# Products of a tile of zeros on TensorE, in the stretches in which it has nothing to do

## The edit

A tile of zeros in bfloat16 is added, 124 x 248, and a helper `keep` that gives TensorE products of that tile with the bfloat16 identity, one for every 0.107 us of its argument, without any wait. They write a PSUM bank that is not read in that block. Calls of it stand at the head of TensorE's instructions in the blocks, ahead of their first wait or as the only TensorE work of the block, and in two places behind a wait for other engines; in the attention blocks also at the end.

```diff
+        self.still = self.sb("nothing_bf16", [P, 2 * P], BF16)
...
+    def keep(self, pe, us, bank=7):
+
+        for _ in range(int(us / 0.107)):
+            pe.matmul(self.bank(bank)[0:P, 0:2 * P], self.identb[:, :], self.still[:, :], start=True, stop=True)
...
 def norm(...)
+        if by_tile:
+            idle = 0.7 + 0.3 * nt + (0.1 * nt if gamma is not None else 0) + (0.1 * nt if beta is not None else 0)
+        else:
+            idle = 5.3 if center else 1.5 + 0.27 * nt
...
+            @block.tensor
+            def _(pe):
+                self.keep(pe, idle)
+
             if turned is not None or parts is not None:
...
 softmax_attention
                     if i == 1:
+                        self.keep(pe, 0.6, 5)
                         make_values()
...
+                self.keep(pe, 1.2, 0)
...
 causal_product
                 unturn(self.seqs - 1)
+                self.keep(pe, 1.2, 0)
...
-    def softmax_block(self, x, groups, width, before=None, after=None, cleared=None):
+    def softmax_block(self, x, groups, width, before=None, after=None, cleared=None, idle=0.0):
 
         with self.block() as block:
+            @block.tensor
+            def _(pe):
+                self.keep(pe, idle)
...
 route
-
+                self.keep(pe, 4.3 + 0.26 * nt)
                 pe.wait_ge(s["normed"], 2)
...
-        self.softmax_block(sc3, self.nt, WIN, cleared=self.windows)
+        self.softmax_block(sc3, self.nt, WIN, cleared=self.windows, idle=1.2)
...
+                self.keep(pe, 3.4)
                 pe.wait_ge(s["mask_ready"], 1)
...
 phase_tables
+            @block.tensor
+            def _(pe):
+                pe.wait_ge(s["first_part"], 1)
+                self.keep(pe, 4.0)
...
 memory
+            @block.tensor
+            def _(pe):
+                pe.wait_ge(s["copied_d"], 4)
+                self.keep(pe, 11.8)
...
-        self.softmax_block(self.GL2, self.nt, 2, after=combine)
+        self.softmax_block(self.GL2, self.nt, 2, after=combine, idle=6.0)
...
-        self.softmax_block(self.GL.rearrange("p t (n e) -> p (t n) e", e=NE), NT * NH, NE, after=mix)
+        self.softmax_block(self.GL.rearrange("p t (n e) -> p (t n) e", e=NE), NT * NH, NE, after=mix, idle=6.8)
...
-        self.softmax_block(self.GL2b, NT, NH, after=out)
+        self.softmax_block(self.GL2b, NT, NH, after=out, idle=3.0)
...
 inner_layer
+                self.keep(pe, 2.1)
                 pe.wait_ge(s["exp_ready"], 1)
...
 last_part
+            @block.tensor
+            def _(pe):
+                self.keep(pe, 10.2)
...
+            @block.tensor
+            def _(pe):
+                self.keep(pe, 3.0)
...
+            dve.memset(t.still[:, :], 0.0).then_inc(s["step_dve"], 1)
```

More of the change, by code:

```diff
@@ L1737, in _ @@
                 link(dve.tensor_tensor(self.H, self.H, self.A, ALU.add))
+            @block.tensor
+            def _(pe):
+                self.keep(pe, 1.5)
             @block.gpsimd
@@ L1755, in add_residuals @@
         with self.block() as block:
+            @block.tensor
+            def _(pe):
+                self.keep(pe, 0.7)
             @block.vector
@@ L1830, in _ @@
             def _(pe):
+                self.keep(pe, 0.9)
                 pe.wait_ge(s["mask_ready"], 1)
@@ L1850, in _ @@
                 sp.wait_ge(self.arrived, 16 * 9)
+            @block.tensor
+            def _(pe):
+                self.keep(pe, 1.2)
             @block.gpsimd
@@ L2208, in product_keys, with _ @@
         with self.block() as block:
+            @block.tensor
+            def _(pe):
+                self.keep(pe, 5.2)
             @block.gpsimd
@@ L2575, in own_sequence, with _ @@
         with t.block() as block:
+            @block.tensor
+            def _(pe):
+                t.keep(pe, 0.9)
             @block.sync
```

## What the kernel has to compute

```python
h = tok(x)                       # softmax over 9 neighbours, tanh scores
h = h + relu_attention(layernorm(h))
h = h + gelu_mixture(layernorm(h))          # 8 experts, top 2, and a shared one
h = h + phase_memory(layernorm(h))          # causal sums with cos/sin phases, gates, norm
h = h + expert_heads(layernorm(h))          # 4 heads x 4 experts, causal softmax
h = h + softmax_attention(layernorm(h))
h = h + product_keys(layernorm(h))          # top-16 pairs of keys, tables, 8 heads
h = h + inner_transformer(layernorm(h))     # 4 layers of linear attention and a gelu MLP
return h + rope_attention_and_mixture(layernorm(h))
```

## Where the time went without the edit

| | before |
|---|---|
| median of 3 runs | 1992.85 us (1990.98 to 1994.98) |
| profiled execution | 1989.72 us |
| span of its slowest core (core 4) | 1988.1 us |
| spans of the other cores | 1981.7 to 1987.2 us |
| TensorE products busy | 1483.6 us, 75% of the span |
| VectorE busy | 1107.5 us, 56% |
| ScalarE busy | 762.5 us, 38% |
| mean granted TensorE clock of the cores | 0.822 to 0.830 |

### One profiled run, no edit

How to read it: one execution, slowest core, us unless ns; L and a number is a source line. 1 busy time by engine, 2 the same in 40 slices (tenths; PEclk the granted TensorE clock), 3 DMA queues, 4 the chain that set the end, 5 groups by cost and what they waited for, 6 DMA issues and landing times. The chain is left out here.

```text
span 1988.1 us, 29395 instructions; the slowest of 8 cores (1981.7 to 1988.1 us)
## 1 busy us (share of the span) xinstructions
PE 1483.6 (75%) x6999; PEld 978.4 (49%) x6999; DVE 1107.5 (56%) x3666; ACT 762.5 (38%) x1503; POOL 124.1 (6%) x367
## 2 busy tenths in 40 slices
PE   2669864678864699993629988998998997555475
PEld 1345453345453466663316665665665664333243
DVE  3635435635434344434478857965974885333434
ACT  2315531324541233331316645654653663232232
POOL 1110010110000100000020100000000000000100
PEclk9769875778876699995759999998998999666677
DMA  5200000000000500000001021021002003000000
GB/s 141 69 1 1 1 0 1 0 1 1 1 0 0 178 1 1 1 1 0 1 1 32 1 102 32 1 101 32 1 14 103 16 0 140 20 11 10 0 1 3
DMA packets 14428, 50.80 MB, mean 26 GB/s; under 512 B 2344, under 2 KB 7208, under 8 KB 12360
## 3 DMA queue, kind: packets, MB, share of 16 engines
q1 hardware_dynamic: 14280, 49.22, 8.1%
HBM read 43.02 MB, written 0.10 MB: 22 GB/s over the span
## 5 line engine op out<-in xcount | busy, mean ns | idle before, releaser
L2149 PE MATMUL psum<-hidden,tables 128*128 128x372 f32 x1024 | 402.6, 476 | 2.0 <-DVE hidden L2189 2.0
L2159 ACT ACTIVATE hidden<-psum 128x372 f32<-128x372 f32 x512 | 245.3, 481 | 168.8 <-PE psum L2133 153.2
L2133 PE MATMUL psum<-score_parts,pair_of_keys 128*128 128x372 f32 x512 | 307.9, 605 | 0.0
L2189 DVE SCALAR_TENSOR_TENSOR hidden<-psum,hidden 128x372 f32<-128x372 f32 x512 | 269.9, 540 | 58.9 <-ACT hidden L2159 54.2
L2149 PEld LDWEIGHTS psum<-hidden,tables 128*128 128x128 f32 x1024 | 182.9, 189 | 65.6 <-issue 5.8
L522 PE MATMUL psum<-weights_shared,xn_of_part 124*64 124x124 f32 x171 | 44.1, 411 | 149.8 <-DVE xn_of_part L465 83.8
L2133 PEld LDWEIGHTS psum<-score_parts,pair_of_keys 128*128 128x128 f32 x512 | 96.7, 189 | 59.5
L1589 DVE TENSOR_TENSOR expert_hidden<-expert_hidden,psum 128x372 f32<-128x372 f32 x144 | 75.8, 543 | 61.7 <-ACT expert_hidden L1572 61.3
L397 ACT ACT_TABLE_LOAD x48 | 61.6, 1283 | 125.2 <-PEq L388 125.2
L522 PEld LDWEIGHTS psum<-weights_shared,xn_of_part 124*64 124x64 f32 x171 | 26.3, 156 | 163.7 <-issue 161.0
L1572 ACT ACTIVATE expert_hidden<-psum,weights_sequences 128x372 f32<-128x372 f32 x144 | 77.9, 570 | 55.0 <-PE psum L1525 54.8
(11 more groups left out here) (498 smaller groups left out, 2759.9 us busy)
## 6 DMA issues: line engine op xcount, KB each, us to landing
tables<-in_tables SPq DMA_DIRECT2D x10, 2048.0 KB, 13.2
windows<-in_x SPq DMA_DIRECT2D x12, 504.0 KB
score_parts<-score_parts SPq DMA_DIRECT2D x64, 93.0 KB, 2.2
key_head_weights<-in_head_weights SPq DMA_DIRECT2D x10, 288.0 KB, 13.2
layer_weights<-in_layers SPq DMA_DIRECT2D x5, 480.0 KB, 3.5
tables<-in_pack_late SPq DMA_DIRECT2D x1, 1872.0 KB, 7.5
weights_own<-in_pack_own SPq DMA_DIRECT2D x1, 1692.0 KB, 13.4
weights_heads<-in_pack_heads SPq DMA_DIRECT2D x1, 1352.0 KB, 7.6
```

Source lines behind the costliest of these rows:

```text
L2133: pe.matmul(Z(n), self.PICK[:, 128 * (c % 8):128 * (c % 8) + 128], self.SPLIT[:, u, c // 8, 0:width(u)], start=True, stop=True).then_inc(s ...
L2149: pe.matmul(KV(u), self.TABLES[u // 2][:, 128 * c:128 * c + 128], PK(m), start=(c == 0), stop=(c == NC - 1)).then_inc(s["pv_ready"], 1)
L2159: act.activation(E(n), Z(n), ACT.Exp).then_inc(s["exp_ready"], 1)
L2189: dve.scalar_tensor_tensor(PK(n), Z(n), 0.0, E(n), ALU.is_gt, ALU.mult).then_inc(s["picked"], 1)
```

## Forecast, written ahead of the run

The prediction took a chain passing from engine to engine as the bound: VectorE's norm, then TensorE's slow products. Of at most 160 us it took 107, then half, about 55: 1993 less 55 is 1938 us, range 1880 to 1985.

## Timing with the edit

Change in run time: -2.6%.

The kernel after takes 1940.47 us (median of 4 runs, 1936.95 to 1948.44) against 1993.91 us before (median of 4). The ratio is 0.9735, with a 95% interval of 0.9699 to 0.9771. The profiled execution took 1939.4 us, its slowest core (core 7) spans 1937.9 us, and the mean granted clock of the cores, which lay between 0.822 and 0.830, now lies between 0.927 and 0.936.

What follows compares the result with a forecast made beforehand.

Steps and rivals of the forecast that it cites:

- TensorE's products run at half speed behind the waits: In 18 of 40 slices the granted clock is at 0.7 or under, with TensorE busy about 460 us there.
- 107 us of faster products out of at most 160: Full clock over TensorE's 460 us in low-clock slices returns at most 160 us; two thirds taken, about 107 us.
- half of this is not had: Of 107 us, about 55 us gained: gaps remain around the norms, and some products overlap later-ending VectorE and ScalarE work.
- The strongest way to slower: Clock stays low, inner-layer fillings take 7.4 us, some 50 blocks delay products: about 2060 us; chance of slower 0.12.

## Looking back

### Why the prediction was right, and where one step of it was not

**That TensorE's products run at half speed behind the waits, and that filling the waits with products of zeros (the fillings) speeds them up: right, and this is the main cause of the outcome.** The kernel fell from 1993.9 to 1940.5 us, ratio 0.9735 (0.9699 to 0.9771). The mean granted clock rose from 0.82 to 0.93 and the busy time of all other TensorE products fell from 1483.6 to 1367 us. With as many filling instructions, but one column of weights and two columns of zeros in each, the clock stayed at 0.83, the other products at 1478 us and the time at 1995.4 us, 1.0018 of the kernel before. So the work of the fillings makes the gain, through the clock, and not their presence in TensorE's queue.

The Trainium skill, "TensorE: Matmul & The Clock Gate", section "Wait — 56ns, not 53.3ns?", has a product in a row of them take its columns over 2.4 GHz plus about 2.5 ns, or its columns over 1.2 GHz in the cold state; by an estimate from this, 248 columns are 106 and 207 ns. The trace agrees at both levels: at a granted clock of 1.00, 34 filling products took 3.78 us and 19 took 2.19 us, which is 106 ns for each of the 15 between, and at 0.50 the products begin 207 ns apart.

**The size, 107 us of faster products out of at most 160: right.** It measured 116 us. The other 44 us were not had; with a mean clock of 0.93 and not 1.00, some gaps are left.

**That half of this is not had, because the clock falls in the gaps and because some products overlap other engines' work: the size was right and the reason for the greater part wrong.** This is the step that failed. The gaps are already within the 116 us, which is more than the 107 us forecast. How much was hidden by overlap shows when the span is split by which engine works. A real product is any but the fillings, and overlapping ends of products count once, so that the faster products come to 111 us here.

| us of the span of the slowest core | before | after | after, fillings without work | fillings at six tenths | after, loop moved |
|---|---|---|---|---|---|
| real products alone | 463.4 | 382.4 | 460.4 | 404.0 | 377.4 |
| real products beside VectorE or ScalarE | 1020.3 | 990.6 | 1019.4 | 999.4 | 989.7 |
| VectorE or ScalarE without real products | 381.0 | 398.3 | 380.4 | 392.8 | 401.2 |
| none of these, or fillings alone | 123.4 | 166.6 | 133.7 | 129.5 | 154.5 |

Of the 111 us, 81 lay where TensorE worked alone and 30 beside VectorE or ScalarE. Where VectorE or ScalarE works on after a product that has become shorter, nothing is gained: the third row grew by 17 us, and so much was hidden by overlap. The larger loss is the 43 us by which the last row grew, time in which none of the three engines does any real work, and the prediction had no term for it. So the total, 53 us against 55, agrees by luck in this part. On all eight cores the last row is 120 to 123 us before and 160 to 167 us after. The runs show two costs in it.

- *Instructions fetched anew.* It is the place of the product-key loop behind the added instructions that matters: in the kernel after, the loop's body lies, by count, across 8 packets of 256 TensorE instructions instead of 7, and is fetched again in each iteration (87 instruction packets in the span instead of 45). The three later iterations start 4.0 to 4.7 us after VectorE's end instead of 0.9 us, some 10.5 us in all, and the first eight products then run at the half clock, 5.30 us instead of 2.74 us. The fillings without work leave this cost alone in the last row, which is 10 us above before. With the loop moved by 108 instructions, by cutting 54 filling products in two halves each, both went away, and against the unmoved kernel on the same chip the last row fell from 164.9 to 154.5 us and the time from 1939.8 to 1924.6 us. Without the fillings in its body, but in the old place, the loop was still fetched again (87 packets, 1935.4 us), so its length is not the cause.
- *Late fillings.* A filling product takes 106 ns at the full clock and twice that at the half one; a filling that enters at the low clock can so end late, and the products behind it wait: 34 products took 6.33 us instead of 3.78 us and held the transposes back until 1.67 us after the norm. In 13 places this sums to 14.5 us (the time from the other engine's end to the first real product, less the usual 0.15 us), and one more filling, in the block of the phase tables, ended 4.4 us after VectorE's last work. With nearly all fillings at six tenths the late ends ahead of the norms vanished, the late starts of the loop vanished with them, and the last row fell to 129.5 us, but the other products took 32 us more busy time. The 1930.7 us of that run hold the return of the loop's starts, which was worth 15 us when the loop alone was moved; so it is not shown that shorter fillings gain anything by themselves.

Together these are some 29 us of the 43. The other 14 us are not put to single places. With six tenths of the fillings and the loop's starts as before, all but 6 of the 43 us are gone, which suggests that most of these 14 go with the length of the fillings too.

**The strongest way to slower, a filling at the low clock that takes twice its argument and delays real products: it came true in part.** It priced 7.4 us against a wait of 5.95 us in the inner layer; the late fillings there took 5.45 to 6.62 us, as the clock rose while they ran, and held the transposes back by 0.4 to 1.8 us. But it took the clock to stay low throughout and some 50 places to be late, 75 us in all (1993 and 75 are 2068, not the 2060 us stated). It was 14 places and 19 us: elsewhere the clock was up when the filling began, rose while it ran, or the wait was longer.

### What to carry to other kernels

Where TensorE waits for a norm or a softmax, and the products after it run at half clock on the path, products of zeros in the wait are worth having, but price a filling at the speed it has when it enters at the low clock, and check in the trace that it ends before the engine it bridges. Read the gain in two parts: the busy time of the real products, and the time in which neither they nor VectorE nor ScalarE work, as the growth of this shows what the fillings cost. Added instructions also move everything behind them: in a program with loops look at the instruction packets, and at the idle time ahead of the first instruction of an iteration.

### What the runs showed of the hardware

- A loop body of 1673 or 1705 TensorE instructions stayed loaded through its four iterations where it touched 7 packets of 256 instructions (45, 54 and 60 instruction packets in the span), and was fetched anew each time where by the same count it touched 8 (87 packets), with the longer body on either side. The start of a later iteration then came 3.9 to 4.9 us after the last other engine, instead of 0.9 to 1.4 us. The Trainium skill, "Runtime: NRT & Kernel Launch", section "Instruction fetch mechanics", tells of blocks of 256 instructions and of room for 2048 instructions on TensorE, and that a taken branch out of the current window of two blocks has to wait for the fetch. The block of 256 agrees with the packets here. The window of two does not: where the body touched 7 blocks, a jump back over more than 1600 instructions, six blocks, went without any such packet. That is the measurement, and it decides.
- Filling products of a single weight column and two columns of zeros left the clock where it was: 2181 of them in the span, a mean clock of 0.825 to 0.832 against 0.822 to 0.830 without them.
